# The low-part products of an output tile moved behind its eight other products

**Trace summary.** One profiled execution on the slowest core, in us unless ns is written; L12 is line 12 of the kernel. 1 busy time (PEld: TensorE's weight loads), 2 busy tenths in 40 slices (PEclk: granted clock), 3 DMA queues, 4 the chain that ended last, 5 costly groups with the idle time before them and its releaser, 6 DMA issues. The chain is left out here.

```text
span 2455.1 us, 32770 instructions
## 1 busy us (share of the span) xinstructions
PE 2342.8 (95%) x10816; PEld 1062.9 (43%) x10816; DVE 2037.1 (83%) x2660; ACT 1999.8 (81%) x3458; POOL 1885.4 (77%) x1414
## 2 busy tenths in 40 slices
PE   4399999999999999999999999999999999999997
PEld 2144444444444444444444444444444444444443
DVE  4689898988979889898988989889897877777764
ACT  5888878888788888879879788988878888877963
POOL 2887878778787878878878787778877777778763
PEclk9699999999999999999999999999999999999999
DMA  4377677777877777677797677776699666667745
GB/s 155 89 194 202 166 193 204 189 201 185 269 203 200 201 203 185 162 212 202 210 277 197 171 196 189 212 201 179 167 266 249 171 181 171 147 171 198 180 108 133
DMA packets 244202, 465.64 MB, mean 190 GB/s; under 512 B 16448, under 2 KB 37952, under 8 KB 244032
## 3 DMA queue, kind: packets, MB, share of 16 engines
q1 hardware_dynamic: 174400, 329.32, 38.4%
q0 software_dynamic: 69632, 134.23, 32.8%
HBM read 307.25 MB, written 156.24 MB: 189 GB/s over the span
## 5 line engine op out<-in xcount | busy, mean ns | idle before, releaser
L470 PE MATMUL banks<-n_hi,w_hi 128*128 128x512 f16 x3584 | 1362.4, 380 | 64.0 <-POOL n_lo L889 61.2
L470 PE MATMUL banks<-n_lo,w_hi 128*128 128x512 f16 x3584 | 1362.2, 380 | 0.0
L470 PE MATMUL banks<-n_hi,w_lo 128*128 128x512 f16 x3584 | 1361.6, 380 | 0.0
L560 ACT ACTIVATE n<-xs,coef 128x128 f32<-128x128 f32 x2048 | 856.7, 506 | 74.6 <-DVE coef L741 74.6
L542 ACT ACTIVATE banks<-banks,bias,z_scale 128x512 f32<-128x512 f32 x512 | 362.4, 745 | 263.6 <-DVE banks L666 259.4
L470 PEld LDWEIGHTS banks<-n_hi,w_hi 128*128 128x128 f16 x3584 | 351.3, 98 | 493.7 <-issue 45.4
L470 PEld LDWEIGHTS banks<-n_hi,w_lo 128*128 128x128 f16 x3584 | 351.5, 98 | 425.5 <-issue 4.4
L470 PEld LDWEIGHTS banks<-n_lo,w_hi 128*128 128x128 f16 x3584 | 351.4, 98 | 421.6 <-issue 3.2
L712 DVE SCALAR_TENSOR_TENSOR gated<-banks,threshold,gated 128x1024 f32<-128x1024 f32 x256 | 328.4, 1283 | 112.9 <-ACT banks L550 110.0
L883 POOL DMA_DIRECT2D gated<-out_t x192 | 235.6, 1227 | 208.8 <-DVE gated L712 204.9
L723 DVE BATCH_NORM_STATS2 stats<-xs 128x6 f32<-128x256 f32 x1024 | 353.8, 414 | 19.0 <-DMA xs<-x_t 12.3
(11 more groups left out here) (72 smaller groups left out, 1918.6 us busy)
## 6 DMA issues: line engine op xcount, KB each, us to landing
out_t<-gated SPq DMA_DIRECT2D x256, 512.0 KB, 5.9
xs<-out_t SPq DMA_DIRECT2D x192, 512.0 KB, 6.0
gated<-out_t POOLq DMA_DIRECT2D x192, 512.0 KB, 7.1
xs<-x_t SPq DMA_DIRECT2D x64, 512.0 KB, 6.0
gated<-x_t POOLq DMA_DIRECT2D x64, 512.0 KB, 7.4
landed<-w_t SPq DMA_DIRECT2D x26, 512.0 KB, 4.6
w_split<-split_hi SPq DMA_DIRECT2D x84, 128.0 KB, 5.0
w_split<-split_lo SPq DMA_DIRECT2D x84, 128.0 KB, 2.0
```

Source lines behind the costliest of these rows:

```text
L470: last = nc.tensor.matmul(banks[:, bank(step, phase, e // 2).start + e % 2, :], w[:, phase, e, k * P:(k + 1) * P], n[:, quarter, k, :], st ...
L560: last = nc.scalar.activation(of_sample(to, s), of_sample(src, s), ACT.Identity, scale=coef[:, b % 2, 0, col:col + 1], bias=coef[:, b % 2, ...
```

**Old kernel.**

| | before |
|---|---|
| median of 3 runs | 2457.64 us (2455.68 to 2459.0) |
| the profiled execution: its time, its span | 2456.69 us, 2455.1 us |
| TensorE (PE) busy | 2342.8 us, 95% |
| VectorE (DVE), ScalarE (ACT), GpSimd (POOL) busy | 83%, 81%, 77% |
| matmuls of the tiles (three groups of 3584) | 10752 |
| 1300 to 1900 us: PE busy, matmuls | 592.48 of 600 us, 2750 |
| 1900 to 2400 us: PE busy, matmuls | 500.00 of 500 us, 2318 |
| 0 to 100 us: PE busy, granted clock | 28.31 us, 0.84 |

**Computes.**

```python
def _L0_conv_ref(coeffs, W, b, threshold):
    gate = jax.nn.sigmoid(jnp.einsum('bcnd,ed->bcne', coeffs, W) + b)
    gated = coeffs * gate
    return jnp.where(jnp.abs(gated) < threshold, jnp.float32(0.0), gated)
...
x = x + _L0_conv_ref(_gn(x), L0_conv_W, L0_conv_b, L0_conv_threshold)
...
# x is (64, 16, 8, 1024) float32; _gn normalises over 32 groups of channels; layers 1 to 3 alike
```

**Patch.** The two loops of a tile change places. Before, a tile went chunk by chunk and did the three products of a chunk together, after a wait for the low part of the chunk's pair. Now it goes product by product: high weights by high input for the four chunks, low weights by high input for the four chunks, and last high weights by low input for the four chunks. The high part of a pair has a wait of its own in the first of these, and the low part's wait stands in the last. The waits for the reloaded weights are parted in the same way.

```diff
-                for k in range(QUARTER):
-                    if e == 0 and k % 2 == 0:
-                        wait_low(pe, step, phase, k // 2)
-                    if step == 0 and k == 0:
-                        pe.wait_ge(w_lo_ready, first_split(phase, e))
-                    if e == 0 and k == 0 and step % layer_steps == 0 and layer > 0:
-                        pe.wait_ge(w_reloaded[0][phase], 16 * layer)
-                        pe.wait_ge(w_reloaded[1][phase], 16 * layer)
-                    for w, n in ((w_hi, n_hi), (w_hi, n_lo), (w_lo, n_hi)):
+
+                for w, n in ((w_hi, n_hi), (w_lo, n_hi), (w_hi, n_lo)):
+                    for k in range(QUARTER):
+                        if step == 0 and w is w_hi and n is n_hi and k == 0:
+                            pe.wait_ge(w_lo_ready, first_split(phase, e))
+                        if e == 0 and k == 0 and n is n_hi and step % layer_steps == 0 and layer > 0:
+                            pe.wait_ge(w_reloaded[0 if w is w_hi else 1][phase], 16 * layer)
+                        if e == 0 and k % 2 == 0 and w is w_hi and n is n_hi:
+                            pe.wait_ge(hi_ready, split_pair(step, phase, k // 2))
+                        if e == 0 and k % 2 == 0 and n is n_lo:
+                            wait_low(pe, step, phase, k // 2)
                         last = nc.tensor.matmul(
                             banks[:, bank(step, phase, e // 2).start + e % 2, :],
                             w[:, phase, e, k * P:(k + 1) * P], n[:, quarter, k, :],
-                            start=(k == 0 and w is w_hi and n is n_hi), stop=(k == QUARTER - 1 and w is w_lo))
+                            start=(k == 0 and w is w_hi and n is n_hi), stop=(k == QUARTER - 1 and n is n_lo))
                 last.then_inc(products, 1)
```

**After the run.** New time over old: 0.9939, so faster.

The changed kernel takes 2440.21 us (median of 6 runs, 2439.79 to 2441.33), the kernel before 2455.3 us (6 runs beside it, 2452.34 to 2459.0). The ratio is 0.9939, 95% interval 0.9926 to 0.9951: 15.1 us faster. The profiled execution took 2440.78 us, with a span of 2439.2 us against 2455.1.

The account below looks back on a forecast made before the run. The prediction took TensorE to bound the kernel and summed 2457.6 - 10.3 (twelve low-part waits) - 1.3 (start) = 2446.0 us. It gave 8 chances in 10 for 2440 to 2452 us.

Parts of the forecast that it names:

- TensorE bounds the kernel: From 1900 to 2400 us TensorE is never idle and starts a matmul every 0.216 us.
- the change acts only on its waits for the low part: No matmul is added or removed, so only PE's low-part waits can change: 61.2 us in 15 waits.
- 0.86 us at each of twelve waits: At each weight preparation four matmuls, 4 x 0.216 us, move into the second pair's low-part wait; 10.3 us in all.
- The forecast for the start: In the S2_T2 tile four matmuls at 0.42 us move ahead of the second pair's low part: 1 to 1.7 us.
- the waits for high parts would cost nothing: The new high-part wait stands 0.86 us ahead of the old low wait; a low part takes over 1.1 us more.
- nothing would be given back later: Little given back, other engines being 10 to 20% idle; otherwise PSUM bank waits give 2463 us (slower: chance 0.03).
- it put the lateness down to GpSimd: About twelve waits, some 22 us together, come one to each weight preparation, when GpSimd is late.

**Why the prediction was right, and where it was short.**

- That TensorE bounds the kernel, and that the change acts only on its waits for the low part, was right. With the new order of products but the waits at their old places, the kernel took 2457.9 us against 2455.8 (ratio 1.0008, 0.9999 to 1.0017), and moving these waits alone took it from there to 2440.2.
- **The main cause of the gain** is that the wait for the second pair's low part stands four matmuls later in the first tile of a phase, and TensorE does them while GpSimd finishes. This was forecast as 0.86 us at each of twelve waits, one to each preparation of weights, 10.3 us in all. Matmul by matmul, the lead over the kernel before grows at exactly these twelve places, by 0.89 to 0.96 us at nine of them, and nowhere else behind the first step. The waits themselves fell from 22.3 to 9.8 us together.
- **The term that was missed** is TensorE's clock. Two of the twelve waits of the kernel before, those of 2.20 and 2.17 us, were followed by eight matmuls at 1.2 GHz, 0.43 us apart and not 0.216, which cost 1.6 and 1.7 us. The shorter waits of the changed kernel (at most 1.24 us) have none behind them: 3.3 us more gain. With the waits made longer, to 2.5 to 3.1 us, by placing them eight matmuls earlier than in the changed kernel, eleven of twelve had it and the time rose to 2483.0 us, where the longer waits alone give 2461. That is the step that fell short: the sum took a wait at its own length, while its cost was the length and, behind the longest, about 1.7 us of slow matmuls. The window table of the kernel before, at 0.99 of the full clock in two stretches with only 671 matmuls each, would have shown it.
- The forecast for the start, 1 to 1.7 us from the first step, was right at its place and too high in the sum. Ten matmuls and not six were done when the low part came, but about 10 us later the small matmuls over the weights' sums waited 2.09 us for an addition of VectorE that came no sooner. Measured from the first matmul of a tile, the first step became 0.8 us shorter; as that matmul came 0.69 us later in this trace, the lead behind the step was 0.13 us. With the new order and the old waits the first step became shorter by 0.8 us as well, so this part of the gain is not owed to the moved wait. In both traces TensorE is back at full clock about 4 us sooner than in the kernel before (105.4 and 105.2 us against 109.3). An earlier engine gains only up to the next wait for something that didn't move.
- That the waits for high parts would cost nothing held: behind the first step there is none in the trace. That nothing would be given back later held too: in the changed kernel, behind its first step, no wait for VectorE or ScalarE is listed. With the low products put off further, behind the second tile, it did not: the time fell to 2434.3 us and not to 2430. One new wait of 1.89 us for VectorE's addition, with slow matmuls behind it, cost 3.8 us against the changed kernel; VectorE had stood 3.46 us shortly before, for input that was still being loaded.
- The account of the 16.0 us between the two traces: 12 x 0.86 = 10.3 us from the place of the wait, 3.3 us from the clock, 0.1 us from the start. The 2.3 us that are left lie in GpSimd's low part coming 0.6 us earlier at step 1, 0.9 us earlier at step 9 and up to 0.1 us elsewhere, measured against TensorE. The kernel with the new order and the old waits had a wait of 1.24 us at step 1 and one of 1.65 us at step 9, where the kernel before had 1.80 and 2.17, so the first of these and half of the second come without the wait being moved; why was not settled. Against that kernel's trace, from which the changed one differs by the place of the waits alone, the lead grows by 14.4 us at the twelve waits: 10.4 from the place, 3.4 from two falls of the clock, and 0.6 us are left.
- The time, 2440.2 us, lies 5.8 us below the forecast of 2446, barely above the lower end of 2440. About 2 us of that is the kernel before, which was 2457.6 us in its first three runs and 2455.3 over six; the other part is the clock and the earlier low parts, less the start. That the time still lies in the range, by 0.2 us, is in part luck: the range had no term for the clock.
- Behind all twelve waits stands one instruction of VectorE, which the prediction did not see: it put the lateness down to GpSimd. VectorE's low half of the third part of the next weights lasts 10.3 us, ScalarE and then GpSimd come late after it, and with that instruction taken out of the kernel before (its part of the low weights not computed) the kernel took 2429.3 us with no such wait left.

**What to carry to other kernels.**

When one operand of a sum comes late, put its products last: that is worth what the engine can do in the meantime and not more, four matmuls here. Price a wait of TensorE by its length and by the matmuls behind it; if they start at twice their usual distance, shortening the wait a little may give back more than it shortens. And follow the chain ahead of a wait beyond the engine that is named as its releaser: moving the wait gained 15 us of the 26 that the cause, two engines further up, was worth.

**What the hardware showed that was not expected.**

**A two-input instruction of VectorE and GpSimd's work stand still for each other.** The same instruction, 128x1024 from `landed` and `split_hi` (both in SBUF), took 2.28, 4.94 and 10.29 us in one preparation. In the timeline of the kernel before, with the rows of GpSimd that lie beside them, the last one that ended before VectorE's row did among them:

```profile
1756.48 2.28 DVE L784 SCALAR_TENSOR_TENSOR split_lo<-landed,w_scale,split_hi 128x1024 f16<-128x1024 f32 x1
1793.64 4.94 DVE L784 SCALAR_TENSOR_TENSOR split_lo<-landed,w_scale,split_hi 128x1024 f16<-128x1024 f32 x1
1816.58 10.29 DVE L784 SCALAR_TENSOR_TENSOR split_lo<-landed,w_scale,split_hi 128x1024 f16<-128x1024 f32 x1
```

```profile
1755.44 2.24 POOL L928 TENSOR_TENSOR landed<-landed 128x512 f32<-128x512 f32 x1
...
1794.92 2.58 POOL L889 TENSOR_TENSOR n_lo<-t_b,n_hi 128x1024 f16<-128x1024 f32 x1
...
1820.83 2.66 POOL L889 TENSOR_TENSOR n_lo<-t_a,n_hi 128x1024 f16<-128x1024 f32 x1
1822.92 2.86 POOL L900 TENSOR_TENSOR t_a<-n 128x1024 f32<-128x1024 f32 x1
```

GpSimd's rows end at 1757.68, 1797.50 and 1825.78, VectorE's at 1758.76, 1798.58 and 1826.87: 1.08, 1.08 and 1.09 us later, whatever had gone before. It reads as an instruction that makes no progress while one GpSimd instruction follows on another, and needs about 1.1 us once it gets its turn. In the long stretches each row of GpSimd begins 0.5 to 0.6 us ahead of the end of the one before it. Where VectorE comes first it is GpSimd that stands, as in the changed kernel:

```profile
715.09 1.28 DVE L786 SCALAR_TENSOR_TENSOR split_lo<-landed,w_scale,split_hi 128x1024 f16<-128x1024 f32 x1
715.27 3.33 POOL L902 TENSOR_TENSOR t_a<-n 128x1024 f32<-128x1024 f32 x1
```

The same instruction of VectorE took 1.28 us here, and the `t_a` beside it 3.33 us, where a `t_a` took 2.36 us at 1819.42. VectorE's additions with one input in PSUM (`u_sum<-u_sum,banks`) took about 1.2 us at any time. The Trainium skill, "GPSIMD Engine Reference", section "Key points", says that GpSimd shares its SBUF interfaces with VectorE and contends with VectorE's instructions that have two SBUF inputs; the trace agrees, and shows how far it goes: 10.3 us in place of 1.28. It was read from the traces and not tried by itself.

**The clock falls behind some waits of about 2 us, and not behind others.** In the trace of before, waits of 2.20 and 2.17 us had the half clock behind them, one of 2.02 us had none; with the new order and the old waits, one of 1.95 us had it and one of 2.04 us had not; at 2.5 to 3.1 us it was eleven of twelve. So length alone does not decide it, and what else does was not tried. The Trainium skill, "TensorE: Matmul & The Clock Gate", section "What's actually happening", gives the clock two levels, 1.2 and 2.4 GHz; the distances of 0.43 and 0.216 us agree. Such falls would also fit the scatter: the runs of before range from 2450.8 us to 2459.5, those of the changed kernel only from 2439.8 to 2441.3. But this was not shown run by run, and the granted clock averaged over a run does not count them: with VectorE's long instruction taken out it is 0.988, with no fall in the trace between 111 and 2400 us, and in the kernel before, with two, 0.988 as well.
